# A threshold search on Trainium2: the order of two products that close each round

## The chip, the cores and the metric

The kernel runs on one core of a Trainium2 chip. The metric is the device time of one execution in microseconds (us). Three runs of the kernel before the change took 668.82, 669.52 and 674.29 us; the median is 669.52 us.

## The reference, cut to what matters

The program is a small model of four residual layers over x of shape (2, 2048, 128) in float32: a complex recurrent mixer, a mixture-of-experts feed-forward layer, a linear attention, and the same feed-forward layer again. The change concerns the feed-forward layer, which therefore runs twice. Each of its 16 experts takes the `top_k` tokens with the largest logits among all 4096, with `top_k` = 256:

```python
xn = xf / rms * norm_weight
logits = xn @ router_weight.T + router_bias
probs = jax.nn.softmax(logits, axis=-1)
_, idx = jax.lax.top_k(logits.T, top_k)
xe = xn[idx]
h = gelu(einsum('ecd,efd->ecf', xe, fc1_weight) + fc1_bias)
y = einsum('ecf,edf->ecd', h, fc2_weight) + fc2_bias
gates = take_along_axis(probs.T, idx, axis=1)
output = zeros.at[idx].add(y * gates), divided by the sum of gates per token
```

## The kernel before, in words

The kernel is written by hand for five engines with their own instruction streams, which meet at semaphores: PE (TensorE, `pe`), DVE (VectorE, `dve`), ACT (ScalarE, `act`), POOL (GpSimd) and SP, which issues DMAs. The same function `feed(f)` stands in each engine's stream and is run with f = 0 and f = 1, for the two feed-forward layers.

Within `feed`, the logits lie in a tile `L` of 128 partitions by 512 columns (an expert has 8 partitions). Instead of sorting, the kernel finds each expert's 256th largest logit by a search over the bits of a floating-point number: 30 rounds (`SPLIT = 30`), one for each bit, in which a candidate threshold `cand` is compared with all logits and the number of larger ones decides the next candidate. A round needs four engines, in a closed loop:

1. When `cand` is ready (semaphore `cand_ready`), DVE counts the logits above it in the first 320 columns (`ts(junk[:, 0:DCOL], ...)` in `bit`, line 1468, recorded under the helper's line 1265, with an accumulator read after it) and raises `counted`. The counts lie in `cf[:, 0:1]`.
2. At the same time ACT sums the signs of the differences in the other 192 columns (line 743, also with an accumulator read) and raises `signed`. The sum lies in `sg`. Between rounds ACT also writes one normalised tile of rows (`norm_tile`, line 730).
3. PE adds up the eight partitions of each expert with three matmuls of one column into the same PSUM column, `ps[:, 2, 0:1]` (`total_of_both`, lines 1059 to 1066): a constant (line 1062, waits for `cand_ready`), the counts (line 1064, waits for `counted`) and the signs (line 1066, waits for `signed`). The last one closes the accumulation group and raises `totalled`. Each matmul has its own weight load, which carries the wait: `big` for the first two and `half_less` for the third.
4. Meanwhile DVE works out the two possible next candidates (`hit` and `miss`, recorded under line 1260), and once `totalled` is up it picks one of them (line 1478, recorded under 1265) and raises `cand_ready`.

DVE and PE run the 30 rounds as loops (`Fori`) of ten rounds that are written out (`BITS = 10`), so the number a semaphore must reach is a loop register plus a constant. On PE, k is the round's number from 1 to 30 in a search; the waits are for k + 32 f (`cand_ready`, as `NR = 32`), k + 1 + 34 f (`counted`, as `NCOUNT = 34`) and k + 30 f (`signed`). ACT's 30 rounds are written out with constants. After the 30 rounds, `total(31)` (lines 1049 to 1057) makes one last comparison with counts alone, in two products: a constant and, after its own wait, the counts (line 1057).

Other engines' work in the stretch: POOL writes normalised rows and the softmax; DVE's `bit` has some extra reductions (line 1460) in the first rounds. After the search the mask, the table of chosen rows (`tab`), the gathers and the experts' matmuls follow in order.

Of the kernel before, what the change touches and what calls it, by code (L numbers as in the profile page):

```python
# [37 lines left out]
def build(nc, x, wa, wx, wo, vr, vi, vrT, viT, h0r, h0i, wqkvT, woutT, nw, rwT, rb, f1T, f1b, f2T, f2b, out):  # L38
# [31 lines left out]
    with ExitStack() as ctx:  # L70
        def sb(name, shape, dt=F32):
            return ctx.enter_context(nc.sbuf_tensor(name, shape, dt))

        def sem(name):
            return ctx.enter_context(nc.semaphore(name))

        ps = ctx.enter_context(nc.psum_tensor("ps", [P, 8, GW], F32))
# [54 lines left out]
        big = sb("big", [P, P], BF16)  # L132
        cf = sb("cf", [P, 4], F16)
        sg = sb("sg", [P, 1], F16)
        half_less = sb("half_less", [P, P], BF16)
# [123 lines left out]
        counted, totalled, both_ready = sem("counted"), sem("totalled"), sem("both_ready")  # L259
        signed, even_ready = sem("signed"), sem("even_ready")  # L260
# [6 lines left out]
        SPLIT = NR - 2  # L267
# [604 lines left out]
        def _(pe):  # L872
# [80 lines left out]
            for k in range(NK):  # L953
                at = AT_FIRST + AT_STEP * k
                pe.wait_ge(xT_ready, 2 * k + 2)
                for i in range(2):
# [8 lines left out]
                    if k + 1 < NK:  # L965
# [8 lines left out]
                             start=True, stop=True).then_inc(mt_prod, 1)  # L974
# [33 lines left out]
            for m in range(NK):  # L1008
# [3 lines left out]
                for b in range(NB):  # L1012
                    g = b * NK + m
                    nc.tensor.matmul(ps[:, 2 * m + b, :], ident[:, :], xs[:, g * TPG:(g + 1) * TPG, :].rearrange("p t d -> p (t d)"),
                                     start=False, stop=False, skip_group_check=True)
# [8 lines left out]
            def feed(f):  # L1024
# [34 lines left out]
                def total_of_both(k):  # L1059

                    pe.wait_ge(cand_ready, k + f * NR)
                    nc.tensor.matmul(ps[:, 2, 0:1], big[:, :], cf[:, 2:3], start=True, stop=False)
                    pe.wait_ge(counted, k + (f * NCOUNT + 1))
                    nc.tensor.matmul(ps[:, 2, 0:1], big[:, :], cf[:, 0:1], start=False, stop=False)  # L1064
                    pe.wait_ge(signed, k + f * SPLIT)
                    nc.tensor.matmul(ps[:, 2, 0:1], half_less[:, :], sg[:, 0:1], start=False, stop=True).then_inc(totalled, 1)

                total(0)
                with pe.Fori(0, SPLIT, BITS) as r:
                    for j in range(BITS):  # L1070
                        total_of_both(r + (j + 1))
# [679 lines left out]
```

## Time and profile before

| | |
|---|---|
| three runs | 668.82, 669.52, 674.29 us |
| median | 669.52 us |
| span of the profiled execution | 668.4 us |
| busy: PE, DVE, ACT, POOL | 382.9, 417.8, 223.2, 352.8 us |
| first search (stretch 168.0 to 205.5) | 37.5 us |
| second search (stretch 491.0 to 529.5) | 38.5 us |

The profile is of one execution on the chip. Its span, from the first to the last instruction, is 668.4 us, and all starts below are in microseconds from its start. PE stands for matmuls and PEld for weight loads; PEldq is the sequencer of PE, whose register instructions have rows of their own and count as no busy time. In the rows of a timeline the first number is a start, the second a duration.

### The profile page before, as it was taken

How to read it: one execution, taken by the hardware profiler on the slowest of the kernel's cores; microseconds unless marked ns; L12 is line 12 of the kernel's file. 1: busy time of each engine (PE TensorE's matmuls, PEld its weight loads, DVE VectorE, ACT ScalarE, POOL GpSimd, SP SyncE). 2: the span in 40 equal slices, each digit the busy share in tenths (PEclk: the TensorE clock that was granted, in tenths of full speed). 3: DMA queues.
4: the chain of work that ended last, by engine and by line, in shares of the span. 5: the costliest groups of instructions: out<-in, count | busy, mean ns of one | idle time of the engine just before them, and what ended most of it. 6: DMA issues, size and time to landing. Idle time of an engine off the chain costs nothing.

```text
span 668.4 us, 7963 instructions
## 1 busy us (share of the span) xinstructions
PE 382.9 (57%) x2254; PEld 272.5 (41%) x2254; DVE 417.8 (63%) x1206; ACT 223.2 (33%) x539; POOL 352.8 (53%) x383
## 2 busy tenths in 40 slices
PE   4887648046332297578006778998833218875740
PEld 3554414044111196567002445554421117765640
DVE  6688999997888412213184999999688862212120
ACT  2576100015761042223005544444277212322110
POOL 6027980003100478788432897988641017788753
PEclk9999888568555598988656798888965557989895
DMA  6880000005034223334845666766060712333322
GB/s 152 310 336 0 0 0 1 0 1 189 1 75 67 29 54 47 43 43 35 168 107 122 178 163 169 181 157 168 12 177 0 142 7 54 43 44 46 42 20 19
DMA packets 64873, 56.91 MB, mean 85 GB/s; under 512 B 14784, under 2 KB 52288, under 8 KB 63552
## 3 DMA queue, kind: packets, MB, share of 16 engines
q1 hardware_dynamic: 46976, 46.30, 25.9%
q0 software_dynamic: 11264, 8.99, 10.3%
q10 hardware_dynamic: 6592, 1.15, 1.1%
q8 instruction: 17, 0.28, 0.2%
q14 instruction: 24, 0.20, 0.1%
HBM read 38.78 MB, written 17.37 MB: 84 GB/s over the span
## 4 chain that ended last, share of the span: by engine, by line
DVE 29%; POOL 18%; PE 18%; issue 15%; DMA 14%; ACT 3%; DVEq 1%; ACTq 1%; SPq 0%; POOLq 0%
DVE arena L1260 12%; POOL acc L543 6%; POOL out L543 5%; POOL arena L530 4%; DMA out<-arena,idx 4%; DMA acc<-arena,idx 4%; DVE arena L1265 3%; DVE tk L1265 3%; DMA tab<-tb 2%; POOL tb L605 2%; PE ps L961 2%; DVE bst L1272 2%; DVE arena L1661 2%; PE ps L1064 2%; POOL arena L600 1%
## 5 line engine op out<-in xcount | busy, mean ns | idle before, releaser
L1260 DVE TENSOR_TENSOR arena<-ps,arena 128x256 f32<-128x256 f32 (+1 forms) x74 | 30.9, 427 | 139.8 <-DMA acc<-arena,idx 57.4
L530 POOL DMA_INDIRECT arena<-tab,idx x64 | 62.8, 982 | 80.0 <-DMA tab<-tb 61.1
L768 ACT ACTIVATE arena<-ps,b 128x256 f32<-128x256 f32 x128 | 50.2, 476 | 144.2 <-PE ps L1126 144.2
L1126 PE MATMUL ps<-arena,f1w 128*128 128x256 f32 x256 | 72.5, 434 | 17.6 <-DVE arena L1264 14.2
L605 POOL TENSOR_TENSOR tb<-arena 128x512 f32<-128x512 f32 x64 | 70.7, 1126 | 12.3 <-PE ps L1187 10.8
L1136 PEld LDWEIGHTS ps<-f2w,arena 128*128 128x128 f32 x512 | 64.7, 199 | 4.2 <-issue 1.9
L1136 PE MATMUL ps<-f2w,arena 128*128 128x128 f32 x512 | 64.6, 281 | 1.8 <-DVE arena L1265 1.8
L1126 PEld LDWEIGHTS ps<-arena,f1w 128*128 128x128 f32 x256 | 53.2, 219 | 27.1 <-DVE arena L1264 15.9
L543 POOL DMA_INDIRECT out<-arena,idx x32 | 51.1, 1596 | 22.2 <-DMA out<-arena,idx 12.4
L1260 DVE TENSOR_TENSOR arena<-arena 128x256 f32<-128x256 f32 (+22 forms) x109 | 56.8, 555 | 2.2
L543 POOL DMA_INDIRECT acc<-arena,idx x32 | 50.6, 1580 | 9.8 <-issue 7.6
L1661 DVE TENSOR_TENSOR_SCAN arena<-arena,ps 128x256 f32<-128x256 f32 x64 | 46.1, 725 | 2.1 <-issue 1.4
L1265 DVE TENSOR_SCALAR_CACHE_REDUCE arena<-arena,tk 128x320 f16<-128x320 f32 (+1 forms) x66 | 36.9, 562 | 3.4 <-DVE tk L1265 0.8
L495 POOL CAST arena<-ident 128x128 f16<-128x128 f32 x2 | 0.6, 290 | 70.6 <-DVE sd L1268 70.6
L743 ACT ACTIVATE arena<-arena,tk 128x192 f16<-128x192 f32 x60 | 27.3, 455 | 26.3 <-DVE tk L1265 25.3
L1004 PE MATMUL ps<-tb,arena 64*128 64x128 f32 x192 | 15.9, 329 | 33.8 <-DVE arena L1260 28.1
L1110 PE MATMUL ps<-ident,arena 128*128 128x128 f32 x64 | 14.4, 311 | 36.4 <-DMA arena<-tab,idx 29.4
L1149 PE MATMUL ps<-ident,stage 128*128 128x128 f32 x32 | 7.5, 377 | 45.7 <-DVE stage L1295 32.1
L462 POOL TENSOR_TENSOR stage<-arena 128x512 f32<-128x512 f32 (+4 forms) x13 | 14.3, 1100 | 35.0 <-DVE tb L1337 33.6
L710 ACT ACTIVATE xs<-ps 128x512 f32<-128x512 f32 x8 | 4.3, 595 | 79.6 <-PE ps L1004 79.6
L1004 PEld LDWEIGHTS ps<-tb,arena 64*128 64x128 f32 x192 | 14.6, 237 | 38.7 <-DVE arena L1260 29.1
L1272 DVE BATCH_NORM_STATS2 bst<-xs 128x6 f32<-128x128 f32 x128 | 26.2, 276 | 6.5 <-DMA xs<-in_x 3.2
(273 smaller groups left out, 952.2 us busy)
## 6 DMA issues: line engine op xcount, KB each, us to landing
arena<-vd SPq DMA_DIRECT2D x63, 256.0 KB, 4.9
tab<-tb SPq DMA_DIRECT2D x8, 576.0 KB, 9.6
f1w<-in_f1T SPq DMA_DIRECT2D x4, 1024.0 KB, 12.3
f2w<-in_f2T SPq DMA_DIRECT2D x4, 1024.0 KB, 14.3
acc<-tb SPq DMA_DIRECT2D x8, 256.0 KB, 18.8
arena<-in_f2b SPq DMA_DIRECT2D x2, 1024.0 KB, 5.8
acc<-xs SPq DMA_DIRECT2D x8, 256.0 KB, 6.1
xs<-acc SPq DMA_DIRECT2D x8, 256.0 KB, 5.3
```

What stands on the lines that cost most here:

```text
L530: pool.indirect_dma_start(out=XE[:, e % RX, h, :], out_offset=None, in_=tab[f], in_offset=bass.IndirectOffsetOnAxis(ap=idx[:, i:i + 1], ax ...
L543: pool.indirect_dma_start(out=outf if f else acc[e % 2], out_offset=bass.IndirectOffsetOnAxis(ap=idx[:, i:i + 1], axis=0), in_=yv[:, e % 2 ...
L605: pool.tensor_tensor(by_pairs(QS[:, i, :]), sums_for(i, r), by_pairs(qn[:, r, :]), ALU.mult).then_inc(qs_ready, 1)
L743: nc.scalar.activation(eq[:, DCOL:GW], even[:, DCOL:GW], ACT.Sign, bias=tk[:, 0:1], scale=-1.0, accum_out=sg[:, 0:1]).then_inc(signed, 1)
L768: last = nc.scalar.activation(hT[:, e % 2, t, :], ps[:, 2 * (e % 2) + t // 2, (t % 2) * CAP:(t % 2 + 1) * CAP], ACT.Gelu, bias=b1[:, e, t: ...
L1004: last = nc.tensor.matmul(ps[:, 2 * m + b, t * D:(t + 1) * D], values[rows, :], MB[rows, i, b, :], start=(i == 2 and t == 0), stop=(i == 1 ...
L1126: last = nc.tensor.matmul(ps[:, 2 * (e % 2) + t // 2, (t % 2) * CAP:(t % 2 + 1) * CAP], f1w[:, e, t * P:(t + 1) * P], xeT[:, e % 2, :], st ...
L1136: last = nc.tensor.matmul(ps[:, 6 + m % 2, h * P:(h + 1) * P], hT[:, m % 2, t, h * P:(h + 1) * P], f2w[:, m, t, :], start=(t == 0), stop=( ...
L1260: return nc.vector.tensor_tensor(o, a, b, op)
L1265: return nc.vector.tensor_scalar(o, a, s1, s2, op0, op1, **kw)
L1272: V.did(nc.vector.bn_stats(bst[:, g * TPG + t, :], xs[:, g * TPG + t, :]))
L1661: nc.vector.tensor_tensor_scan(ring[:, i, sums_of(n % 2)], kv_even[:, even_slot(i), :], ps[:, 0, u % 2 * HW:(u % 2 + 1) * HW], ring[:, i, ...
```

## The change

In `total_of_both` the product with the signs is issued ahead of the product with the counts. The wait for `signed` moves with the one, the wait for `counted` with the other, and the counts' product now closes the accumulation group and raises `totalled`. Operands, weights, the number of instructions and all other engines' streams stay as they are.

```diff
@@ -1060,10 +1060,10 @@
                     pe.wait_ge(cand_ready, k + f * NR)
                     nc.tensor.matmul(ps[:, 2, 0:1], big[:, :], cf[:, 2:3], start=True, stop=False)
+                    pe.wait_ge(signed, k + f * SPLIT)
+                    nc.tensor.matmul(ps[:, 2, 0:1], half_less[:, :], sg[:, 0:1], start=False, stop=False)
                     pe.wait_ge(counted, k + (f * NCOUNT + 1))
-                    nc.tensor.matmul(ps[:, 2, 0:1], big[:, :], cf[:, 0:1], start=False, stop=False)
-                    pe.wait_ge(signed, k + f * SPLIT)
-                    nc.tensor.matmul(ps[:, 2, 0:1], half_less[:, :], sg[:, 0:1], start=False, stop=True).then_inc(totalled, 1)
+                    nc.tensor.matmul(ps[:, 2, 0:1], big[:, :], cf[:, 0:1], start=False, stop=True).then_inc(totalled, 1)
```

## Rows read from the trace of the kernel before

**Rows 1.** The page's chain that ended last, shares of the span by engine

```profile
DVE 29%; POOL 18%; PE 18%; issue 15%; DMA 14%; ACT 3%; DVEq 1%; ACTq 1%; SPq 0%; POOLq 0%
```

**Rows 2.** Busy time and granted clock in the stretches of the two searches

```profile
core 0: us, PE busy (x) PEld busy (x) DVE busy (x) ACT busy (x) POOL busy (x), PEclk, DMA share, GB/s
168.00:205.50 37.50, 11.89 (x90) 7.08 (x90) 31.31 (x155) 24.94 (x83) 3.83 (x6) 0.50 0.31 59
491.00:529.50 38.50, 12.31 (x91) 7.41 (x91) 31.90 (x158) 24.66 (x81) 6.86 (x10) 0.50 0.40 83
```

**Rows 3.** Timeline of a regular round, first search: start, duration, engine, line, operation

```profile
176.63 0.45 ACT L743 ACTIVATE arena<-arena,tk 128x192 f16<-128x192 f32 x1 [0.25 <-DVE tk L1265]
176.63 0.55 DVE L1265 TENSOR_SCALAR_CACHE_REDUCE arena<-arena,tk 128x320 f16<-128x320 f32 x1
...
176.99 0.19 ACT L743 ACTIVATION_READ_ACCUMULATOR arena<-arena,tk 128x1 f16 x1
...
177.10 0.09 DVE L1265 DVE_READ_ACCUMULATOR arena<-arena,tk 128x1 f16 x1
...
177.24 0.10 PEld L1064 LDWEIGHTS ps<-cf,big 128*128 128x128 bf16 x1 [0.49 <-DVE arena L1265]
177.25 0.19 PE L1064 MATMUL ps<-cf,big 128*128 128x1 f16 x1 [0.40 <-DVE arena L1265]
177.26 0.12 PEld L1066 LDWEIGHTS ps<-sg,half_less 128*128 128x128 bf16 x1
177.30 0.17 PE L1066 MATMUL ps<-sg,half_less 128*128 128x1 f16 x1
177.50 0.28 DVE L1265 TENSOR_SCALAR tk<-ps,tk 128x1 f32<-128x1 f32 x1 [0.17 <-PE ps L1066]
...
177.82 0.55 DVE L1265 TENSOR_SCALAR_CACHE_REDUCE arena<-arena,tk 128x320 f16<-128x320 f32 x1
```

**Rows 4.** View of line L1066: who waited for it, us and times

```profile
  DVE tk L1265: 8.1, 45
```

**Rows 5.** Register instructions of L1063 and L1065: duration min/median/max, first and last start

```profile
L1063 PEldq ALU_OP  x60: 32/32/42, 167.7 to 528.3; - x60
...
L1065 PEldq ALU_OP  x6: 32/32/32, 492.4 to 519.4; - x6
...
L1065 PEldq ALU_OP  x1: 32/32/32, 493.6 to 493.6; - x1
```

**Rows 6.** Timeline of the first search's last comparison, one product after its wait

```profile
206.64 0.19 PE L1057 MATMUL ps<-cf,big 128*128 128x1 f16 x1 [1.04 <-DVE arena L1265]
206.87 0.28 DVE L1265 TENSOR_SCALAR tk<-ps,tk 128x1 f32<-128x1 f32 x1 [0.28 <-PE ps L1057]
```

**Rows 7.** Timeline of the second search's second round

```profile
492.99 0.55 DVE L1265 TENSOR_SCALAR_CACHE_REDUCE arena<-arena,tk 128x320 f16<-128x320 f32 x1
...
493.61 0.19 PE L1064 MATMUL ps<-cf,big 128*128 128x1 f16 x1 [0.41 <-DVE arena L1265]
...
493.68 0.10 PEld L1066 LDWEIGHTS ps<-sg,half_less 128*128 128x128 bf16 x1
...
493.69 0.18 PE L1066 MATMUL ps<-sg,half_less 128*128 128x1 f16 x1
493.91 0.28 DVE L1265 TENSOR_SCALAR tk<-ps,tk 128x1 f32<-128x1 f32 x1
...
494.23 0.55 DVE L1265 TENSOR_SCALAR_CACHE_REDUCE arena<-arena,tk 128x320 f16<-128x320 f32 x1
```

**Rows 8.** Timeline of two rounds of the first search with a late DVE

```profile
173.50 0.17 PE L1066 MATMUL ps<-sg,half_less 128*128 128x1 f16 x1
173.69 0.15 DVE L1260 TENSOR_TENSOR tk<-tk,nb 128x1 uint32<-128x1 uint32 x1
...
180.23 0.45 ACT L743 ACTIVATE arena<-arena,tk 128x192 f16<-128x192 f32 x1 [0.31 <-DVE tk L1265]
...
180.59 0.55 DVE L1265 TENSOR_SCALAR_CACHE_REDUCE arena<-arena,tk 128x320 f16<-128x320 f32 x1 [0.39 <-DVE tk L1265]
```

## The prediction and its working

> **What bounds the kernel now.** I read the page's chain first. No engine fills the span; the chain passes from DVE to POOL, PE and DMAs, and nearly a sixth of it is "issue" [rows 1]. The kernel is a row of stages tied by latency, and the change touches one kind of stage, which occurs twice: the threshold search of each feed-forward layer. The table of stretches shows the two searches at 37.5 and 38.5 us, 76 us of the 668.4 us span. In both PE is busy for a third of the time, at a granted clock of 0.50, the lower of its two levels (1.2 GHz). DVE is busy for 31 to 32 us of each [rows 2]. So PE is not short of time. What a search costs is 30 turns of one closed loop, and only the order of events in the loop counts.
>
> Then the timeline of one regular round [rows 3]. DVE's count of 320 columns and ScalarE's sum of signs over 192 columns start together at 176.63. ScalarE's accumulator read ends at 176.99 + 0.19 = 177.18, DVE's at 177.10 + 0.09 = 177.19: the signs are ready 0.01 us ahead of the counts, no more. PE starts L1064's weights at 177.24 and, 0.02 later, L1066's, so L1066 was never held up by the signs. L1064's matmul starts at 177.25, L1066's at 177.30 for 0.17, DVE forms the new candidate at 177.50, and the next count starts at 177.82: a turn of 1.19 us, of which 0.25 runs from PE's first release (177.25) to DVE's use (177.50). That quarter is what the change reorders. It is on the path: DVE's update is recorded as waiting for L1066 in 45 of the 60 rounds, 8.1 us in all [rows 4].
>
> The last thing to look at is what PE's sequencer does between products. Each threshold of a wait inside the loop is k plus a constant, and where no register holds that number yet, a register instruction works it out. The view of line L1063 shows 60 of these, one a round, of 32 ns: the threshold for the counts is new in each round. The view of L1065 shows only 6, all in the second search [rows 5]. The code says why: in the first search signs and candidate wait for the same k, and in the second the signs wait for k + 30 where the candidate waits for k + 32, a number worked out two rounds earlier, except in the first two rounds of each of the three passes of ten.
>
> **The change part by part.** Nothing is added or removed in the operations: 60 sign products and 60 count products trade places, with their weight loads, waits and register instructions. No DMA is moved, and no other queue is touched.
>
> *What a last product alone would be worth.* If the signs were in PSUM long before the counts, only one product would follow the counts. The kernel has that form once in each search, where L1057 alone follows its wait: matmul at 206.64, DVE's use at 206.87, so 0.23 against 0.25 in a round [rows 6]. The most a round can win is therefore 0.02 to 0.03 us. But the signs come only 0.01 ahead [rows 3], and two products started back to back end as they do today, whichever is first; the regular round can win 0.01, from the earlier start.
>
> *What the reordering puts between the products.* Today L1063's register instruction stands ahead of the first of the two late waits, so it runs while PE idles some 0.5 us for DVE; its cover is that idle time, and it costs nothing. After the change it stands behind the wait for the signs. The trace of before shows what a register instruction in that place costs, since L1065's six stand just there, behind the wait for the counts. One of them starts at 493.6 [rows 5], the time at which L1064 is released (its matmul starts at 493.61), not in the idle time ahead. In that round the second weights start at 493.68, 0.07 after the first matmul and not 0.01; the second matmul starts 0.08 after the first, not 0.05, takes 0.18, not 0.17, and DVE's use comes at 493.91, 0.30 after the first matmul and not 0.25. The turn takes 494.23 - 492.99 = 1.24 us [rows 7], against 1.19 [rows 3]. So a register instruction between the two waits costs 0.05 us, matmul start and length together. All six rounds with an L1065 instruction look like this one, and no other round does; the first search has the same loop and branches, and none of this.
>
> After the change every round has one there. Per regular round: +0.05, less the 0.01 by which the first release comes earlier: +0.04 us. The bounds: +0.05 if the signs' lead is worth nothing, and, if the register instruction is hidden after all, -0.01 to -0.03. I take +0.04, since L1065 is the same construct on the same engine in the same loop.
>
> *How many rounds pay.* Four rounds of the first search and three of the second (six of them at the head of a pass of ten) have DVE starting its count later than ScalarE its signs; one is the count at 180.59, beside signs from 180.23 [rows 8]. There the sign product and the register instruction fit ahead of the counts, and the round wins 0.03, or 0.08 where it also had an L1065 instruction: 3 x 0.03 + 2 x 0.08 = 0.25 us won, while in two (heads of the last pass) DVE itself is late by more. Four more rounds have DVE busy with its own late small operations when PE is done, as where its second operation only comes at 173.69, with PE's L1066 already started at 173.50 [rows 8]; there 0.04 is hidden. Three more already pay for an L1065 instruction, which moves to the idle time ahead of the signs, so they swap one for the other and win 0.01. That leaves 60 - 7 - 4 - 3 = 46 rounds at +0.04: 1.84 us. Less 0.25 and the 0.03 of the last three: +1.6 us, some +0.8 in each search. I find no cover for it behind the searches: DVE's mask, the table's write and the gathers follow in one chain.
>
> Behind the waiting sign product on PE's queue stand only the count product and the next round's first product; DVE waits for them, and through the candidate ScalarE does too. ScalarE's row copies (L730) and POOL's tiles have slack in the round.
>
> Against its own execution: 668.4 + 1.6 = 670.0 us span. The median of the three runs is 669.52, 1.1 above that span (the lowest is 668.82, the highest 674.29), so on the scale of the medians 669.52 + 1.6, about 671.1 us.
>
> **The rivals.** *The register instruction runs ahead (faster).* If PE's sequencer went past a waiting product and worked out the next threshold in the idle time, the products would run back to back from the signs' release: 46 rounds at -0.01, the seven late-DVE rounds as above: -0.7 us, 668.8; with the whole 0.03 in 49 rounds and the 0.16, -1.6, 667.9. It decides wherever the instruction at L1063 starts before the sign product is released. Against it: the L1065 instruction of [rows 5] that starts with the release, and its late successor in [rows 7]. For it: the changed order is a new program, and the register could be filled earlier. Chance 0.18. The Trainium skill has a rule to this end: the page Perfetto Trace Analysis, section Tensor Engine Instruction (MATMUL, LD_WEIGHTS), has the semaphore wait take place in a wait queue, with the sequencer free for the next instruction once it has pushed the first; by that rule this rival is what happens. The six L1065 rounds do not agree with it.
>
> *DVE hides it (no change).* DVE's own queue between the count and the update could be the real bound, so that PE's 0.04 finds slack: 669.5. For it: the four rounds just named. Against: in nearly all rounds the update follows L1066's start by the same 0.20, and the six slow rounds with an idle DVE lengthened their turn by the full 0.05. Chance 0.08.
>
> *More than one register instruction (slower still).* The new order of the expressions could make a second threshold new in every round. At 0.05 each that is 46 x 0.09 = 4.1, +3.9 net, 673.4. Against: the set of numbers is unchanged. Chance 0.06.
>
> **How the numbers follow.** The forecast, a small loss of about 1.6 us, has 0.68. Predicted: 671.1 us; its own range runs from 670.2 to 672.0. The range for 8 in 10 takes in no change and the near end of the gain, and on the upper side most of the second-instruction case: 668.7 to 673.0. About 1% (6.7 us) is what a measurement of this kernel can tell from no change. No case reaches it: it would take over 0.11 us in each of the 60 rounds. So within 1% 0.96, slower by over 1% 0.03, faster by over 1% 0.01.
>
> **What would show it.** In the changed profile: in a regular round the sign product's weights start about 0.01 before the counts' signal would have let them; the count product's weights start some 0.08 after them, not 0.01; the register instruction of the counts' wait starts with the sign product's release in about 50 rounds; DVE's update comes 0.04 later and the turn is 1.22 to 1.23 us, each search longer by 0.8. L1265 in the rounds with a late DVE comes 0.03 sooner. If the second weights follow at 0.01 to 0.02, the register instruction ran ahead and the first rival holds. If PE's rows are late but the turn is 1.18, DVE hid it. A search that is longer by 2 us has a second register instruction in each round.

## The result, and the profile after

The changed kernel takes 672.0 us in the median of 22 runs, the kernel before 670.0 us in 22 runs beside them. The ratio is 1.0029, with a 95% interval of 1.0016 to 1.0042: slower by 1.1 to 2.8 us. The profiled execution has a span of 670.0 us, against 668.4.

A regular round of the first search stands as follows in the timeline of the changed kernel (start, duration, engine, line). L1064 is now the product with the signs and L1066 the one with the counts.

```profile
177.00 0.45 ACT L743 ACTIVATE arena<-arena,tk 128x192 f16<-128x192 f32 x1 [0.29 <-DVE tk L1265]
177.00 0.55 DVE L1265 TENSOR_SCALAR_CACHE_REDUCE arena<-arena,tk 128x320 f16<-128x320 f32 x1
...
177.37 0.19 ACT L743 ACTIVATION_READ_ACCUMULATOR arena<-arena,tk 128x1 f16 x1
...
177.48 0.09 DVE L1265 DVE_READ_ACCUMULATOR arena<-arena,tk 128x1 f16 x1
...
177.60 0.10 PEld L1064 LDWEIGHTS ps<-sg,half_less 128*128 128x128 bf16 x1 [0.48 <-ACT arena L743]
177.61 0.18 PE L1064 MATMUL ps<-sg,half_less 128*128 128x1 f16 x1 [0.40 <-ACT arena L743]
177.68 0.10 PEld L1066 LDWEIGHTS ps<-cf,big 128*128 128x128 bf16 x1
177.69 0.18 PE L1066 MATMUL ps<-cf,big 128*128 128x1 f16 x1
177.91 0.28 DVE L1265 TENSOR_SCALAR tk<-ps,tk 128x1 f32<-128x1 f32 x1 [0.21 <-PE ps L1066]
...
178.23 0.55 DVE L1265 TENSOR_SCALAR_CACHE_REDUCE arena<-arena,tk 128x320 f16<-128x320 f32 x1
```

Set it against [rows 3]. The first late product now waits for ACT and is released at 177.60, at once after the sum of signs; the second one's weights follow at 177.68, 0.08 later, where it was 0.02. L1066's row shows no idle time that ended with a wait: DVE's accumulator read had ended at 177.48 + 0.09 = 177.57. DVE uses the sum 0.30 after the first product (177.91 against 177.61), where it was 0.25, and the turn is 178.23 - 177.00 = 1.23 us, where it was 1.19. Over all 58 turns from one start of DVE's count to the next, in both searches, the median is 1.22, against 1.18. The granted clock is not what changed: it is 0.50 and 0.51 in the two searches (stretches 168.0 to 206.3 and 491.5 to 531.0), against 0.50 in both before.

The views of the lines show what lies between (register instructions with count, duration in ns, first and last start; the last row is that of the round above).

```profile
L1063 PEldq ALU_OP  x6: 32/34/36, 493.1 to 521.2; - x6
...
L1065 PEldq ALU_OP  x60: 32/32/42, 169.8 to 531.6; - x60
...
L1065 PEldq ALU_OP  x1: 32/32/32, 177.6 to 177.6; - x1
```

The 60 and the 6 of [rows 5] have changed places. The 60 now belong to the second late wait, and the one of this round starts at 177.6, with the release of the sign product, as all 60 do in their rounds.

How long the searches are is read from the first and the last start of the constant's product (line L1062), which spans 29 turns of each. First the two searches of the kernel before, in the view of that line:

```profile
L1062 PE MATMUL ps<-cf,big x30: 183/186/187, 167.7 to 204.2; 128*128 128x1 f16 x30
...
L1062 PE MATMUL ps<-cf,big x30: 184/186/188, 491.2 to 528.3; 128*128 128x1 f16 x30
```

and then those of the changed kernel:

```profile
L1062 PE MATMUL ps<-cf,big x30: 184/186/188, 169.2 to 206.6; 128*128 128x1 f16 x30
...
L1062 PE MATMUL ps<-cf,big x30: 183/186/188, 493.1 to 531.0; 128*128 128x1 f16 x30
```

36.5 and 37.1 us have become 37.4 and 37.9: +0.9 and +0.8, together +1.7. These rows also show how much single executions differ elsewhere. The changed kernel's first search starts 1.5 us later, though nothing ahead of it was changed; the stretch between the searches is 0.5 shorter (286.5 against 287.0) and what follows the last start is 1.1 shorter (139.0 against 140.1). Those three add up to -0.1, so that the spans differ by 1.6. In the experiments below the sum of the two searches is therefore the measure, and the span is not.

### The profile page after: what moved, and what is told of

Same layout as the page of the kernel before. It is cut to its first block and busy times, and to the rows that moved or that the text cites. A ratio compares the mean times of both kernels' runs of the same rounds, so it can differ in the third digit from the quotient of the medians.

```text
span 670.0 us, 7963 instructions
## 1 busy us (share of the span) xinstructions
PE 389.3 (58%) x2254; PEld 276.4 (41%) x2254; DVE 417.6 (62%) x1206; ACT 222.8 (33%) x539; POOL 352.6 (53%) x383
## 3 DMA queue, kind: packets, MB, share of 16 engines
q10 hardware_dynamic: 6592, 1.15, 1.1%
## 5 line engine op out<-in xcount | busy, mean ns | idle before, releaser
L462 POOL TENSOR_TENSOR stage<-arena 128x512 f32<-128x512 f32 (+4 forms) x13 | 14.3, 1099 | 36.7 <-DVE tb L1337 35.3
```

## The experiments

The theory: PE's sequencer takes up the register instruction only when the product ahead of it is released, and each such instruction between the two late waits makes the second product late by 0.05 us. The rival: the order itself costs, by the weights that change twice in a round or by the counts' product as the closing one. Each kernel's two searches, as above from the starts of the constant's product:

| kernel | order | between the two late waits | searches, us | sum |
|---|---|---|---|---|
| before | counts, signs | nothing (six rounds: one register instruction) | 36.5 + 37.1 | 73.6 |
| changed | signs, counts | one register instruction | 37.4 + 37.9 | 75.3 |
| hoist | signs, counts | nothing | 36.2 + 36.8 | 73.0 |
| own | signs, counts | nothing | 36.2 + 36.9 | 73.1 |
| own_old | counts, signs | nothing | 36.5 + 37.1 | 73.6 |
| between | counts, signs | one register instruction | 37.8 + 38.3 | 76.1 |
| two | signs, counts | one fused register instruction | 37.4 + 38.0 | 75.4 |
| extrawait | counts, signs | one wait (six rounds: one register instruction) | 37.8 + 38.1 | 75.9 |
| chain | signs, counts | two register instructions | 40.1 + 40.5 | 80.6 |
| split304 | counts, signs | nothing, 304 columns for DVE | 36.1 + 36.7 | 72.8 |

Each sum is of one execution, read from starts given to 0.1 us. Kernels with the same order and one instruction between the waits (changed, two) agree within 0.1, and so do hoist and own.

**The register instruction put back (hoist).**

`spare` is a register of PE's, set aside ahead of the loop.

```diff
+                    pe.reg_add(spare, k, f * NCOUNT + 1)
                     pe.wait_ge(signed, k + f * SPLIT)
                     nc.tensor.matmul(ps[:, 2, 0:1], half_less[:, :], sg[:, 0:1], start=False, stop=False)
-                    pe.wait_ge(counted, k + (f * NCOUNT + 1))
+                    pe.wait_ge(counted, spare)
```

> The new order, with the register instruction for the counts' threshold put back ahead of the wait for the signs, so that it runs while PE idles. Theory (a register instruction between the two late waits costs 0.05 us): the second late product's weights start 0.01 to 0.02 after the first's and no longer 0.08; DVE's update comes 0.25 or a little less after the first product; a regular turn is 1.17 us, against 1.18 before and 1.22 with the change; 46 regular rounds at -0.01 and the rounds with a late DVE at -0.03 to -0.08: 0.7 us faster than before, ratio 0.999. Rival (the order itself costs: the weights change twice in a round, or the counts' product as the closing one is slower): the turn stays at 1.22 and the ratio at 1.003.

Measured: ratio to the kernel before 0.9994 (0.9977 to 1.0011). The timeline of a regular round, in which L1067 is the sign product and L1069 that of the counts, and the round's register instruction (view of L1065):

```profile
175.55 0.55 DVE L1268 TENSOR_SCALAR_CACHE_REDUCE arena<-arena,tk 128x320 f16<-128x320 f32 x1
...
176.15 0.18 PE L1067 MATMUL ps<-sg,half_less 128*128 128x1 f16 x1 [0.40 <-ACT arena L743]
176.16 0.11 PEld L1069 LDWEIGHTS ps<-cf,big 128*128 128x128 bf16 x1
176.20 0.17 PE L1069 MATMUL ps<-cf,big 128*128 128x1 f16 x1
176.40 0.28 DVE L1268 TENSOR_SCALAR tk<-ps,tk 128x1 f32<-128x1 f32 x1 [0.16 <-PE ps L1069]
...
176.72 0.55 DVE L1268 TENSOR_SCALAR_CACHE_REDUCE arena<-arena,tk 128x320 f16<-128x320 f32 x1
```

```profile
L1065 PEldq ALU_OP  x1: 32/32/32, 175.6 to 175.6; - x1
```

The register instruction now starts at 175.6, half a microsecond ahead of the sign product. The order is that of the changed kernel, and the 0.08 is gone: 0.01 to the next weights, 0.25 to DVE's use, a turn of 1.17. The searches are 2.3 us shorter than the changed kernel's and 0.6 shorter than before. The order does not cost; what stood between the waits does.

**A semaphore of its own for the loop's counts (own), and the same in the old order (own_old).**

```diff
-        NCOUNT = NR + 2
+        NCOUNT = 4
+        counted_bit = sem("counted_bit")
...
-                    pe.wait_ge(counted, k + (f * NCOUNT + 1))
+                    pe.wait_ge(counted_bit, k + f * SPLIT)
...
-                       ).then_inc(counted, 1)
+                       ).then_inc(counted_bit, 1)
```

The comparisons outside the loop keep `counted`, with smaller numbers. The second kernel has the same lines with the counts' product ahead of the signs'.

> The new order, with a semaphore of its own for the loop's counts, so that their threshold is the number for which the signs wait and no register instruction is needed for it. Theory: as with the hoisted instruction, a regular turn of 1.17 us and 0.7 us faster than before, ratio 0.999; if the instructions that run while PE idles are really free, this kernel and the hoisted one agree to 0.01 us in a turn. Rival (the order itself): turn 1.22, ratio 1.003.

> The old order, counts first and signs last, with a semaphore of its own for the loop's counts, so that no register instruction stands between the two late waits in any round, not even in the six of the second search. Together with the run of the new order with the same semaphore this shows what the order alone is worth. Theory: a regular turn of 1.18 us, 0.01 longer than the new order without a register instruction (1.17), and the six rounds of the second search that took 1.23 fall to 1.18: 0.2 us faster than before, ratio 1.000. Rival (the order matters by more than the lead of the signs): more than 0.02 us between the two orders in a regular turn.

Measured: 0.999 (0.9969 to 1.0011) for own and 0.9999 (0.9979 to 1.002) for own_old. Two starts of DVE's count in a row, first in the new order, then in the old one (timelines):

```profile
175.56 0.55 DVE L1266 TENSOR_SCALAR_CACHE_REDUCE arena<-arena,tk 128x320 f16<-128x320 f32 x1
...
176.73 0.55 DVE L1266 TENSOR_SCALAR_CACHE_REDUCE arena<-arena,tk 128x320 f16<-128x320 f32 x1
```

```profile
175.44 0.55 DVE L1266 TENSOR_SCALAR_CACHE_REDUCE arena<-arena,tk 128x320 f16<-128x320 f32 x1
...
176.62 0.55 DVE L1266 TENSOR_SCALAR_CACHE_REDUCE arena<-arena,tk 128x320 f16<-128x320 f32 x1
```

1.17 and 1.18: with nothing between the waits, the order is worth the 0.01 by which the signs come first, 73.1 against 73.6 us over both searches. Register instructions that stand elsewhere in the round cost nothing that shows: hoist has 114 in its 60 rounds (54 at L1063, for the candidate's wait, and 60 at L1065), own has 60 (54 at L1062, again for the candidate's wait, and six at L1064), none of them between the late waits, and their searches differ by 0.1 us. So the shared threshold does not do away with the working out; it moves it to the wait for the candidate. The old order with nothing between came out at 73.6, where six rounds shorter by 0.05 should have brought 73.3: by the starts of DVE's count only three of the six fell, from 1.23 or 1.24 to 1.18.

**The same delay in the old order (between).** The signs' semaphore is started at 40, so that no register holds its threshold.

```diff
+        SHIFTED = 40
...
+                act.sem_inc(signed, SHIFTED)
...
-                    pe.wait_ge(signed, k + f * SPLIT)
+                    pe.wait_ge(signed, k + (f * (SPLIT + SHIFTED) + SHIFTED))
```

> The old order, counts first and signs last, with the signs' semaphore started at 40, so that its threshold is a number that no register holds and one register instruction stands between the two late waits in each round, as before it did in six. Theory: the second product's weights start 0.08 after the first's in all rounds and a regular turn is 1.23 us, 0.05 longer than before; 46 regular rounds and three with a late DVE at 0.05: 2.5 us slower than before, ratio 1.0035. Rival (the order itself is what costs in the changed kernel): the turn stays at 1.18, ratio 1.000.

Measured: 1.002 (1.0001 to 1.0038). The register instructions between the waits (view of L1067), and the timeline of a regular round (L1066 counts, L1068 signs):

```profile
L1067 PEldq ALU_OP  x60: 32/32/32, 170.6 to 532.9; - x60
```

```profile
176.30 0.55 DVE L1267 TENSOR_SCALAR_CACHE_REDUCE arena<-arena,tk 128x320 f16<-128x320 f32 x1
...
176.91 0.19 PE L1066 MATMUL ps<-cf,big 128*128 128x1 f16 x1 [0.41 <-DVE arena L1267]
176.99 0.10 PEld L1068 LDWEIGHTS ps<-sg,half_less 128*128 128x128 bf16 x1
177.00 0.18 PE L1068 MATMUL ps<-sg,half_less 128*128 128x1 f16 x1
...
177.53 0.55 DVE L1267 TENSOR_SCALAR_CACHE_REDUCE arena<-arena,tk 128x320 f16<-128x320 f32 x1
```

The order of before and the spacing of the changed kernel: 0.08 to the next weights, a turn of 1.23, and +2.5 us over both searches, as the theory had it. With the hoisted instruction this settles it: the new order without the instruction between the waits costs nothing, and the old order with it is slower than the changed kernel.

**What more in the same place costs (two, chain, extrawait, nop).** Two kernels work out the counts' threshold in more steps behind the wait for the signs:

```diff
-                    pe.wait_ge(counted, k + (f * NCOUNT + 1))
+                    pe.reg_add(spare, k, f * NCOUNT)            # two
+                    pe.reg_add(spare, spare, 1)
+                    pe.wait_ge(counted, spare)
...
+                    pe.reg_add(spare, k, f * NCOUNT + 1)        # chain
+                    pe.reg_mul(spare, spare, 3)
+                    pe.reg_div(spare, spare, 3)
+                    pe.wait_ge(counted, spare)
```

> The new order with the counts' threshold worked out in two additions behind the wait for the signs, which the program holds as one fused register instruction. Theory: the delay grows with the length of that instruction, so the second weights start 0.09 to 0.13 after the first and a regular turn is 1.23 to 1.27 us; ratio 1.0035 to 1.0065. Rival (the order itself, with the register instruction hidden): as the changed kernel, 0.08 and 1.22, ratio 1.003.

> The changed kernel with its counts' threshold worked out by two register instructions that can't be fused into one (an addition fused with a multiplication by 3, then a division by 3) behind the wait for the signs. Theory A (each register instruction between the two late waits costs its own time): the second late product's weights start 0.11 us or more after the first's and no longer 0.08, and a regular turn is 1.25 us or longer, 0.03 over the changed kernel; over the 46 regular rounds 1.4 us or more, ratio to the kernel before 1.005 or more. Theory B (a fixed price for the first one, whatever stands in its place): 0.08 and 1.22, ratio 1.003.

Measured: two 1.0032 (1.0013 to 1.0052), chain 1.0108 (1.0067 to 1.0149, from four runs). The two additions became one fused instruction of 37 ns in the median, 5 ns longer than the single one, and the spacing stayed at 0.08 (L1066 is the sign product, L1070 that of the counts):

```profile
L1067 PEldq FUSED_REGOPS  x60: 35/37/48, 168.7 to 530.9; - x60
```

```profile
176.51 0.19 PE L1066 MATMUL ps<-sg,half_less 128*128 128x1 f16 x1 [0.40 <-ACT arena L743]
...
176.59 0.10 PEld L1070 LDWEIGHTS ps<-cf,big 128*128 128x128 bf16 x1
```

The expectation of 0.09 to 0.13 missed, then: the second addition became no instruction of its own and costs nothing that shows. The chain has two instructions in each round, 37 to 51 ns and 42 to 49 ns (the views of its lines, all rounds and then one), and its timeline shows the second product 0.18 behind the first:

```profile
L1067 PEldq FUSED_REGOPS  x60: 37/44/51, 169.5 to 537.1; - x60
...
L1069 PEldq ALU_OP  x60: 42/42/49, 169.6 to 537.2; - x60
...
L1067 PEldq FUSED_REGOPS  x1: 37/37/37, 176.4 to 176.4; - x1
...
L1069 PEldq ALU_OP  x1: 42/42/42, 176.5 to 176.5; - x1
```

```profile
175.83 0.55 DVE L1270 TENSOR_SCALAR_CACHE_REDUCE arena<-arena,tk 128x320 f16<-128x320 f32 x1
...
176.44 0.18 PE L1066 MATMUL ps<-sg,half_less 128*128 128x1 f16 x1 [0.39 <-ACT arena L743]
176.62 0.10 PEld L1071 LDWEIGHTS ps<-cf,big 128*128 128x128 bf16 x1
...
177.16 0.55 DVE L1270 TENSOR_SCALAR_CACHE_REDUCE arena<-arena,tk 128x320 f16<-128x320 f32 x1
```

The turn is 1.33, 0.1 over the changed kernel's: the second instruction adds its own delay, more than the 0.03 that the expectation set as the least and twice the 0.05 of the first. The rows suggest why, though no run tested it: the two start at 176.4 and 176.5 and the weights at 176.62, about 0.1 apart, but with nothing between the waits the second product starts 0.05 after the first anyway [rows 3], which hides part of the first instruction's time and none of the second's. Whether the division is dearer than another addition was not separated.

One kernel in the old order has a second wait in that place, on a semaphore whose value is long reached, and adds no register instruction:

```diff
+                    pe.wait_ge(cand_ready, k + f * NR)
                     pe.wait_ge(signed, k + f * SPLIT)
```

> The old order with a second wait between the two late products, on the candidate's semaphore for the number that is long reached and lies in a register, so that no register instruction is added. Theory: it is the taking up of any further sequencer instruction behind a waiting product that costs, so the second product's weights start 0.05 to 0.08 us after the first's, the turn is 1.21 to 1.24 us and the ratio 1.002 to 1.004. Rival (it is the working out of the register that the next wait reads): 0.015 and 1.18 as before, ratio 1.000.

Measured: 1.0042 (1.0019 to 1.0065). The view of L1066, whose wait became an instruction of its own in 54 rounds (the other six have the register instruction there that the second search had before), and the timeline of a round (L1064 counts, L1067 signs):

```profile
L1066 PEldq EVENT_SEMAPHORE  x54: 51/51/51, 169.0 to 533.0; - x54
```

```profile
177.17 0.55 DVE L1266 TENSOR_SCALAR_CACHE_REDUCE arena<-arena,tk 128x320 f16<-128x320 f32 x1
...
177.79 0.19 PE L1064 MATMUL ps<-cf,big 128*128 128x1 f16 x1 [0.41 <-DVE arena L1266]
177.86 0.10 PEld L1067 LDWEIGHTS ps<-sg,half_less 128*128 128x128 bf16 x1
...
178.40 0.55 DVE L1266 TENSOR_SCALAR_CACHE_REDUCE arena<-arena,tk 128x320 f16<-128x320 f32 x1
```

A wait with nothing left to wait for costs as much as a register instruction: 0.07 to the next weights, a turn of 1.23, +2.3 us over both searches. So it need not be a number that has to be worked out; this other instruction for the sequencer does the same. Its 51 ns against 32 bring no longer delay, so the delay does not simply follow the instruction's length.

The last of this group put a no-operation ahead of the changed kernel's register instruction (`pe.nop(nofuse=True)`):

> The changed kernel with one more sequencer instruction, a no-operation, between the product with the signs and the counts' register instruction. Theory A (the sequencer takes up what follows a waiting product only when that product is released, and each such instruction costs its own time): the second late product's weights start later than 0.08 us after the first's, by at least 0.03 more, and a regular turn is 1.25 us or longer; ratio 1.004 to 1.007. Theory B (only the first such instruction costs, the fixed part being the break in a run of products): the gap stays at 0.08 and the turn at 1.22, ratio 1.003.

Measured: 1.0021 (1.0 to 1.0043), with the changed kernel's spacing of 0.08 and searches of 37.3 + 37.9 us. Its trace has no row for the no-operation, so it cannot be told whether it was executed, and the run does not decide between the two theories; the chain above does.

**A version ahead of both (split304).** With nothing between the waits, in the old order, DVE's share of the columns is cut from 320 to 304.

```diff
-        DCOL = 5 * GW // 8
+        DCOL = 304
```

> The old order with no register instruction between the two late waits, and 304 columns counted by DVE and 208 summed by ScalarE instead of 320 and 192, so that the counts come first by a little and the signs' product is the only one left. Theory: DVE's count is 0.017 us shorter, the signs come 0.01 to 0.02 us after the counts; the two products still start some 0.02 apart, and a regular turn is 1.165 us, 0.01 to 0.015 shorter than before: 0.6 to 0.9 us faster than before, ratio 0.999. Rival (ScalarE's sum grows by more than the count shrinks): turn 1.18 or longer, ratio 1.000.

Measured: 0.9975 (0.9955 to 0.9996) of the kernel before. Timeline (L1065 counts, L1067 signs):

```profile
175.57 0.53 DVE L1266 TENSOR_SCALAR_CACHE_REDUCE arena<-arena,tk 128x304 f16<-128x304 f32 x1
...
176.17 0.19 PE L1065 MATMUL ps<-cf,big 128*128 128x1 f16 x1 [0.39 <-DVE arena L1266]
176.19 0.11 PEld L1067 LDWEIGHTS ps<-sg,half_less 128*128 128x128 bf16 x1
...
176.74 0.53 DVE L1266 TENSOR_SCALAR_CACHE_REDUCE arena<-arena,tk 128x304 f16<-128x304 f32 x1
```

A turn of 1.17, and 0.8 us less over both searches than before and than own_old, which differs in the columns alone. That is 0.0012 of the time and within the interval; the middle of the interval claims more than the searches give.

## Why the prediction was right, and where it was off

The forecast was a loss of 1.6 us, from 0.04 us in each of 46 rounds less some small gains. Measured were +1.7 in the two searches and a ratio whose interval is 1.1 to 2.8 us.

- *The price of a register instruction between the waits*, read from the L1065 rounds of before: 0.08 from product to product, 0.18 for the matmul, 0.30 to DVE's use. All three stand in the rows after, and between showed the same within 0.01 with the order left alone.
- *The number of rounds that pay*: 44 of the 58 turns from one start of DVE's count to the next became 0.03 to 0.05 longer, 1.87 us together, against 46 x 0.04 = 1.84 in the forecast. The other 14 turns add up to -0.24, against -0.28.
- *The signs' lead of 0.01*: the old and the new order differ by that once nothing stands between the waits (1.18 and 1.17).
- *A last product alone is 0.03 faster*: in the changed kernel's round with a late DVE the sign product is done long before, and DVE's use follows the counts' product by 183.09 - 182.86 = 0.23, as in [rows 6] (timeline); its turn went from 1.18 to 1.15:

```profile
182.50 0.19 PE L1064 MATMUL ps<-sg,half_less 128*128 128x1 f16 x1 [0.39 <-ACT arena L743]
...
182.86 0.18 PE L1066 MATMUL ps<-cf,big 128*128 128x1 f16 x1 [0.18 <-DVE arena L1265]
183.09 0.28 DVE L1265 TENSOR_SCALAR tk<-ps,tk 128x1 f32<-128x1 f32 x1
```

- *No cover behind DVE*: DVE's update waits for L1066 in 44 rounds, 9.6 us in all, against the 45 and 8.1 of [rows 4]: the new delay shows there, and the second rival falls.
- *The first rival*, the register instruction that runs ahead, falls by the start at 177.6 in the view of L1065. The Trainium skill's page Perfetto Trace Analysis, section Tensor Engine Instruction (MATMUL, LD_WEIGHTS), frees the sequencer once an instruction is pushed into a wait queue; the rows of this case, 60 here and 6 before, do not agree with that for a register instruction behind a waiting weight load.
- *Small terms that missed and cancelled.* The four rounds in which DVE's own operations are late were put at no change. One of them went from 1.45 us, the round with the late operation of [rows 8] (its count starts at 172.83, the next at 174.28), to 1.40, and the like round of the second search from 1.44 to 1.40. Of the three rounds that were to swap one instruction for the other and win 0.01, two won 0.02 and one went from 1.35 to 1.43. The prediction also read too much into the six L1065 rounds: all show the spacing of 0.08, but it has the turn of all six longer by 0.05, and only four are (1.23 or 1.24), while the other two, 1.35 and 1.74, are no longer than the like rounds of the first search, 1.39 and 1.75. That these terms come within 0.04 us of the forecast together is in part luck. The first of these rounds, in the changed kernel (timeline of DVE):

```profile
174.38 0.55 DVE L1265 TENSOR_SCALAR_CACHE_REDUCE arena<-arena,tk 128x320 f16<-128x320 f32 x1
...
175.19 0.15 DVE L1260 TENSOR_TENSOR tk<-tk,nb 128x1 uint32<-128x1 uint32 x1
...
175.78 0.55 DVE L1265 TENSOR_SCALAR_CACHE_REDUCE arena<-arena,tk 128x320 f16<-128x320 f32 x1
```

There the late operation comes 0.81 after the count's start, where it was 173.69 - 172.83 = 0.86. What holds it up was not tested.
- *The absolute time*, 671.1 against 672.0, is 0.9 short: the three runs gave a median of 669.52 where 22 runs gave 670.0, and the difference of the medians, 2.0, lies 0.4 over the forecast. That the profiled span came out at the 670.0 of the forecast owes something to the stretches outside the searches, whose differences of up to 1.5 us cancelled.

## What to carry to other kernels

In a loop that runs through an engine's last wait, what its sequencer had to do here between two products that become ready together was on the path: look for register instructions and second waits there, and move them ahead of the first wait, where the engine idles anyway. Moving a product moves its wait's arithmetic with it, so read which thresholds a loop works out anew in each round; two late waits that share one number, by a semaphore of their own, need nothing between them. Swapping two inputs that arrive 0.01 us apart is worth 0.01 us, and a few instructions in the old trace that stood in the new place gave its price.

## What the runs showed that was not expected

A second wait whose semaphore is long up costs the second product 0.05 us of a turn, as much as the working out of a number, through an instruction of 51 ns (extrawait). And the second instruction costs more than the first: two register instructions of about 40 ns each put the second product's weights 0.18 us behind the first product and lengthen the turn to 1.33 us, 7.0 us over both searches against the kernel before (chain).
